# Last stage of a graph network: half-array product pairs, and the inverse deviation by square root and reciprocal

**Profiler page.** One profiled execution on the slowest core, in us unless ns is written; L12 is line 12 of the kernel. 1 busy time (PEld: TensorE's weight loads), 2 busy tenths in 40 slices (PEclk: granted clock), 3 DMA queues, 4 the chain that ended last, 5 costly groups with the idle time before them and its releaser, 6 DMA issues. The chain is left out here.

```text
span 2605.4 us, 51942 instructions
## 1 busy us (share of the span) xinstructions
PE 2258.5 (87%) x12618; PEld 1621.3 (62%) x12618; DVE 2087.0 (80%) x6508; ACT 1675.8 (64%) x3360; POOL 1571.2 (60%) x1374
## 2 busy tenths in 40 slices
PE   0898998999989989899899189999959999999993
PEld 0565665666655655666556178888856666666662
DVE  1788888898888988888888378888837888888883
ACT  0687787887788877888877156776643444444442
POOL 2565655656556556565564046666654878888884
PEclk9899999999999999999999599999979999999997
DMA  5555655555556555565556156677746566666671
GB/s 153 155 168 155 172 165 153 172 162 170 158 158 175 163 160 163 157 173 165 157 167 137 35 176 217 225 229 232 231 139 175 165 177 184 178 187 192 178 203 47
DMA packets 270565, 438.20 MB, mean 168 GB/s; under 512 B 90850, under 2 KB 106792, under 8 KB 270290
## 3 DMA queue, kind: packets, MB, share of 16 engines
q1 hardware_dynamic: 192818, 299.07, 39.0%
q0 software_dynamic: 48896, 73.00, 11.2%
q10 hardware_dynamic: 28800, 65.55, 7.0%
HBM read 280.26 MB, written 171.76 MB: 173 GB/s over the span
## 5 line engine op out<-in xcount | busy, mean ns | idle before, releaser
L573 POOL TENSOR_TENSOR r<-q,half 128x4 f32<-128x4 f32 x100 | 102.4, 1024 | 372.0 <-DVE q L947 372.0
L547 POOL DMA_INDIRECT xg<-in_x,sidx x208 | 235.6, 1132 | 101.8 <-issue 61.5
L1166 POOL DMA_INDIRECT x<-x1d,tidx x200 | 224.6, 1123 | 91.7 <-issue 70.7
L1507 POOL DMA_INDIRECT out_rows<-od,tidx x200 | 223.9, 1120 | 57.0 <-issue 56.7
L547 POOL DMA_INDIRECT xg<-in_x,didx x208 | 222.2, 1068 | 56.8 <-issue 56.8
L1494 POOL DMA_INDIRECT xg<-x,sidx x200 | 208.5, 1043 | 65.6 <-issue 60.1
L599 PE MATMUL banks<-r,w_sb 80*96 80x512 f32 (+1 forms) x500 | 243.1, 600 | 0.4 <-DVE p_s L813 0.4
L743 ACT ACTIVATE x1n<-xn,shift,r 128x160 f32<-128x160 f32 x400 | 175.4, 509 | 60.7 <-ACT outn L775 32.8
L1636 ACT ACTIVATE agg<-banks 128x192 f32<-128x192 f32 x200 | 66.2, 331 | 189.4 <-PE banks L1586 189.4
L612 PE MATMUL banks<-id_sb,z 128*96 128x128 f32 (+1 forms) x600 | 93.0, 316 | 106.1 <-DVE h_sb L894 53.2
L775 ACT ACTIVATE outn<-un,shift,r 128x160 f32<-128x160 f32 x400 | 174.6, 513 | 0.0
(11 more groups left out here) (234 smaller groups left out, 7277.5 us busy)
## 6 DMA issues: line engine op xcount, KB each, us to landing
ybc<-edge_rows SPq DMA_DIRECT2D x250, 192.0 KB, 5.2
xn<-in_x SPq DMA_DIRECT2D x100, 320.0 KB, 3.8
x<-x1n ACTq DMA_DIRECT2D x100, 320.0 KB, 3.5
out_rows<-outn ACTq DMA_DIRECT2D x100, 320.0 KB, 2.2
ybc<-edge_rows SPq DMA_DIRECT2D x100, 256.0 KB, 4.3
dline<-dst_line SPq DMA_DIRECT2D x100, 256.0 KB
self_rows<-selfo SPq DMA_DIRECT2D x50, 384.0 KB, 2.4
selfo<-self_rows SPq DMA_DIRECT2D x50, 384.0 KB, 5.7
```

The costliest lines, as they stand in the source:

```text
L547: pool.indirect_dma_start(out=xg[u][:, side * TG + t, :], out_offset=None, in_=x, in_offset=bass.IndirectOffsetOnAxis(ap=idx[:, t:t + 1], ...
L1166: pool.indirect_dma_start(out=x1, in_=x1d[u][:, t, :], in_offset=None, out_offset=bass.IndirectOffsetOnAxis(ap=tidx[u][:, t:t + 1], axis=0 ...
L1507: pool.indirect_dma_start(out=out, in_=od[u][:, t, :], in_offset=None, out_offset=bass.IndirectOffsetOnAxis(ap=tidx[u][:, t:t + 1], axis=0 ...
```

**Starting point.**

- time, median of 3 runs: 2606.59 us
- the profiled execution: its own time: 2607.23 us
- its span in the trace: 2605.4 us
- busy over the span: TensorE, VectorE, ScalarE, GpSimd: 87%, 80%, 64%, 60%
- mean granted clock of TensorE, share of full: 0.957
- busy from 2150 to 2550 us, in the last stage: TensorE, VectorE, ScalarE, GpSimd: 392.37, 344.16, 188.95, 320.98 us
- granted clock in that stretch: 1.00

**Computes.**

```python
xs = s @ W1_s / np.sqrt(MUL0)
xv = jnp.einsum('nmc,mk->nkc', v, W1_v) / np.sqrt(MUL1)
w = jax.nn.silu(edge_embed @ fc_w1 + fc_b1) @ fc_w2 + fc_b2      # 8 -> 64 -> 192 per edge
...
m0_a = w_ss * xs_e * sh0[:, None]
m1_a = (w_sv * xs_e)[:, :, None] * sh1[:, None, :]
m1_b = w_vs[:, :, None] * xv_e * sh0[:, None, None]
m0_b = w_vv * jnp.einsum('emc,ec->em', xv_e, sh1) / np.sqrt(3.0)
...
agg = jax.ops.segment_sum(msg, dst, num_segments=n) / np.sqrt(AVG_DEG)
...
scalars = jax.nn.silu(out_s[:, :MUL0])
gates = jax.nn.silu(out_s[:, MUL0:MUL0 + MUL1])
feats = jnp.concatenate([scalars, gated.reshape(n, MUL1 * 3)], axis=1)
return node_features + feats
...
x = _layernorm(x + _L1_gnn_ref(...), axis=-1)      # (x - m) / jnp.sqrt(v + eps), eps 1e-5
```

**Change tried.**

`l1_xs`, `fc2_s`, `fc2_vs` and `fc2_vv` have 64 rows of weights in place of 128 (the other 64 were zero). `fc2_s` and `fc2_vv` lie in rows 64 to 127; `fc1` writes the hidden layer into both halves. `l1_xs` and `fc2_s` are issued one after the other, likewise `fc2_vs` and `fc2_vv`, each pair of different row halves. The waits for `Ts`, `Tv` and `hid` stand ahead of `l1_xs` together; the last two products come after the second tile's sum. GpSimd's power and VectorE's addition of epsilon give way to ScalarE's square root (after the fourth copy) and VectorE's reciprocal.

```diff
@@ -38,11 +38,12 @@
     ("val_v_sv", 128, 96), ("val_v_vs", 96, 96), ("val_v_next", 96, 96), ("val_v_prev", 96, 96),
     ("out_s", 128, 96), ("out_dotv", 96, 64), ("out_vs", 96, 96),
     ("out_next", 96, 96), ("out_prev", 96, 96), ("proj_s0", 128, 64), ("proj_s1", 128, 64), ("proj_v", 96, 96),
-    ("l1_xs", 128, 128), ("l1_xv", 96, 96), ("fc1", 128, 128), ("fc2_s", 128, 128),
-    ("fc2_vs", 128, 96), ("fc2_vv", 128, 96),
+    ("l1_xs", 64, 128), ("l1_xv", 96, 96), ("fc1", 128, 128), ("fc2_s", 64, 128),
+    ("fc2_vs", 64, 96), ("fc2_vv", 64, 96),
     ("l1_s", 128, 128), ("l1_vs", 96, 96), ("l1_vv", 96, 96),
     ("self_s", 128, 96), ("self_v", 96, 96),
 ]
+HIGH = ("fc2_s", "fc2_vv")
 COL, at = {}, 0
 for _name, _rows, _cols in BLOCKS:
     COL[_name] = (at, _rows, _cols)
@@ -208,7 +209,8 @@
 
         def W(name, rows=None):
             c, r, n = COL[name]
-            return w_sb[0:rows or r, c:c + n]
+            low = 64 if name in HIGH else 0
+            return w_sb[low:low + (rows or r), c:c + n]
 
         def V(name, rows):
             return v_sb[0:rows, VCOL[name]:VCOL[name] + 1]
@@ -1430,6 +1432,7 @@
                 gates, gv = two("gates4", [P, TG, 96]), two("gv4", [P, TG, CV3])
                 uu, od = two("uu4", [P, TG, D]), two("od", [P, TG, D])
                 st, mv = two("st4", [P, TG, 6]), two("mv4", [P, TG, 2])
+                eps_col = sb("eps_col", [P, 1])
                 q, r, shift = two("q4", [P, TG]), two("r4", [P, TG]), two("shift4", [P, TG])
                 flat, group = "p t d -> p (t d)", "a p t -> (a p) t"
                 front = [psum[b] for b in range(4)]
@@ -1495,10 +1498,6 @@
                                                     in_offset=bass.IndirectOffsetOnAxis(ap=sidx[u][:, t:t + 1], axis=0)
                                                     ).then_inc(xg4[u], 16)
 
-                    def root(i, u):
-                        pool.wait_ge(s4["q"], new(i, u))
-                        pool.tensor_tensor(r[u][:], q[u][:], half[:, 0:TG], ALU.pow).then_inc(s4["rstd"], 1)
-
                     def scatter(i, u):
                         pool.wait_ge(s4["idx_ready"], new(i, u))
                         pool.wait_ge(s4["out_ready"], new(i, u))
@@ -1511,7 +1510,6 @@
                     def period(i, u):
                         at = in_turn(i, u)
                         at(GATHER, gather)
-                        at(SUM, root)
                         at(SCATTER, scatter)
 
                     pool.wait_ge(primed_4, 1)
@@ -1543,22 +1541,17 @@
                         job(2, W("fc1"), emb[u][:], "hid_ps")
 
                     def layer_1(i, u):
-                        pe.wait_ge(s4["Ts_sb"], new(i, u))
                         wait_before(pe, s4["m_vv"], i, u)
-                        job(3, W("l1_xs"), Ts[u][:], "xs_ps")
-                        pe.wait_ge(s4["Tv_sb"], new(i, u))
+                        for name in ("Ts_sb", "Tv_sb", "hid_sb"):
+                            pe.wait_ge(s4[name], new(i, u))
+                        job(3, W("l1_xs"), Ts[u][0:64, :], "xs_ps")
+                        job(1, W("fc2_s"), hid[u][64:128, :], "w_s")
                         job(0, W("l1_xv"), Tv[u][:], "xv_ps")
 
-                    def weights_s(i, u):
-                        pe.wait_ge(s4["hid_sb"], new(i, u))
-                        job(1, W("fc2_s"), hid[u][:], "w_s")
-
-                    def weights_vs(i, u):
-                        job(2, W("fc2_vs"), hid[u][:], "w_vs")
-
-                    def weights_vv(i, u):
+                    def weights_v(i, u):
                         pe.wait_ge(s4["q_s"], new(i, u))
-                        job(3, W("fc2_vv"), hid[u][:], "w_vv")
+                        job(2, W("fc2_vs"), hid[u][0:64, :], "w_vs")
+                        job(3, W("fc2_vv"), hid[u][64:128, :], "w_vv")
 
                     def message(i, u):
                         for name in ("m_s", "m_vs", "m_vv"):
@@ -1591,11 +1584,9 @@
                         at(EDGE, hidden)
                         at(NODE, message)
                         at(EDGE, layer_1)
-                        at(EDGE, weights_s)
                         at(NODE, tile, 0)
-                        at(EDGE, weights_vs)
                         at(NODE, tile, 1)
-                        at(EDGE, weights_vv)
+                        at(EDGE, weights_v)
                         at(NODE, tile, 2)
                         at(NODE, tile, 3)
 
@@ -1634,6 +1625,11 @@
                             wait_old(act, s4["o_sb"], i, u)
                         act.wait_ge(s4["agg_ps"], 8 * i + 4 * u + t + 2)
                         nc.scalar.activation(agg[u][:, t, :], psum[6 + t % 2][:, 0:MSG], ACT.Copy).then_inc(s4["agg_sb"], 1)
+
+                    def root(i, u):
+                        act.wait_ge(s4["mv"], new(i, u))
+                        wait_old(act, s4["rstd"], i, u)
+                        nc.scalar.activation(q[u][:], mv[u][:, :, 1], ACT.Sqrt, bias=eps_col[:, 0:1]).then_inc(s4["q"], 1)
 
                     def scale(i, u, m):
                         if m == 0:
@@ -1658,6 +1654,7 @@
                         at(NODE, tile, 1)
                         at(NODE, tile, 2)
                         at(NODE, tile, 3)
+                        at(SUM, root)
 
                     act.wait_ge(primed_4, 1)
                     halves(act, ITERS, SCATTER, period)
@@ -1674,6 +1671,8 @@
                                         selfo[u][:].rearrange("p t f -> p (t f)"), ALU.add).then_inc(s4["o_sb"], 1)
 
                     def shifted(i, u):
+                        dve.wait_ge(s4["q"], new(i, u))
+                        v.reciprocal(r[u][:], q[u][:]).then_inc(s4["rstd"], 1)
                         dve.wait_ge(s4["rstd"], new(i, u))
                         v.scalar_tensor_tensor(shift[u][:], mv[u][:, :, 0], -1.0, r[u][:], ALU.mult, ALU.mult).then_inc(s4["shift"], 1)
 
@@ -1720,8 +1719,6 @@
                         for t in range(TG):
                             last = v.bn_aggr(mv[u][:, t, :], st[u][:, t, :])
                         last.then_inc(s4["mv"], 1)
-                        dve.wait_ge(s4["mv"], new(i, u))
-                        v.tensor_scalar(q[u][:], mv[u][:, :, 1], EPS, None, ALU.add).then_inc(s4["q"], 1)
 
                     def outer(i, u):
                         dve.wait_ge(s4["msgs_sb"], new(i, u))
@@ -1762,6 +1759,7 @@
                         at(SCALE, indices)
                         at(NODE, target)
 
+                    v.memset(eps_col[:], EPS)
                     v.memset(emb[0][:], 0.0)
                     v.memset(emb[1][:], 0.0).then_inc(emb_zero, 1)
                     v.memset(agg[1][:], 0.0).then_inc(s4["prime"], 1)
@@ -1780,7 +1778,8 @@
 
     def blk(name):
         c, r, n = COL[name]
-        return a[:r, c:c + n]
+        low = 64 if name in HIGH else 0
+        return a[low:low + r, c:c + n]
 
     g0 = lambda n: np.asarray(w["L0_gnn_" + n])
     g1 = lambda n: np.asarray(w["L1_gnn_" + n])
@@ -1814,8 +1813,8 @@
         blk("out_prev")[c::3, nxt * 32:nxt * 32 + 32] = g0("Wv_vlin")[96:128]
         blk("proj_v")[c * 32:c * 32 + 32, c::3] = g0("Wpv")
         blk("l1_xv")[c::3, c::3] = g1("W1_v")
-        blk("fc2_vs")[:64, c::3] = g1("fc_w2")[:, 128:160]
-        blk("fc2_vv")[:64, c::3] = g1("fc_w2")[:, 160:192]
+        blk("fc2_vs")[:, c::3] = g1("fc_w2")[:, 128:160]
+        blk("fc2_vv")[:, c::3] = g1("fc_w2")[:, 160:192]
         blk("l1_vs")[c::3, c * 32:c * 32 + 32] = g1("W2_v")[64:96]
         blk("l1_vv")[c::3, :] = g1("W2_s")[64:96]
         blk("self_v")[c::3, c * 32:c * 32 + 32] = g1("Wsc_v")
@@ -1826,7 +1825,7 @@
     blk("av_s")[0::2, 64:128] = g0("Ws_val")[:64]
     for j in range(2):
         blk("l1_xs")[:64, j::2] = g1("W1_s")
-        blk("fc2_s")[:64, 1 - j::2] = g1("fc_w2")[:, 64 * j:64 * j + 64]
+        blk("fc2_s")[:, 1 - j::2] = g1("fc_w2")[:, 64 * j:64 * j + 64]
         vec[64 * j:64 * j + 64, VCOL["gamma_s2"]] = g0("gamma_s")
         vec[64 * j:64 * j + 64, VCOL["beta_s2"]] = g0("beta_s")
         vec[64 * j:64 * j + 64, VCOL["w2_s"]] = (g0("w2_ss"), g0("w2_sv"))[j]
@@ -1838,11 +1837,12 @@
     blk("out_s")[64:128, 64:96] = g0("Wv_vlin")[0:64]
     blk("proj_s0")[:64] = g0("Wps")
     blk("proj_s1")[64:] = g0("Wps")
-    blk("fc1")[:8, :64] = g1("fc_w1")
+    for j in range(2):
+        blk("fc1")[:8, 64 * j:64 * j + 64] = g1("fc_w1")
+        vec[64 * j:64 * j + 64, VCOL["b_fc1"]] = g1("fc_b1")
     blk("l1_s")[1::2, 0:96] = g1("W2_s")[:64]
     blk("l1_s")[0::2, 96:128] = g1("W2_v")[0:64]
     blk("self_s")[:64] = g1("Wsc_s")
-    vec[:64, VCOL["b_fc1"]] = g1("fc_b1")
     vec[P - 1, VCOL["last_row"]] = 1.0
     return a, vec
 
```

**Estimate beforehand.** The prediction took the last stage's loop between engines, 12.05 us per group, as the bound: +1.65 - 0.17 - 0.44 = +1.04 us per group, +52 us for 50 groups, so 2660 us, range 2625 to 2695.

**Outcome.** The kernel now needs 2.1% more time.

The kernel after took 2662.32 us (median of 4 runs) against 2606.57: 1.0213 of the time before, interval 1.0193 to 1.0233. The profiled execution has a span of 2659.1 us, 53.7 more. One of the four launches took 7815.56 us (the other three 2660.89 to 2663.53), and one of the ten with the pairs alone took 4535.71: these two slow runs are left out of the ratios.

A forecast was written before the change was run, and what follows sets the result against it.

The forecast's parts named there:

- Two loads per group, and the residual about 1.65 us later after the fourth sum copy: Last stage, ScalarE: table loads around the root delay the gates, so the residual starts about 1.65 us later per group.
- VectorE's own wait for the root is hidden: Last stage, VectorE: its wait for the square root is covered by the residual's later start; no extra time.
- Layer 1's first product starts about 1.2 us late and does not end last: Last stage, TensorE: this product, now behind hid, starts about 1.2 us late but does not end last.
- A pair of products on the two row halves saves 0.44 us: TensorE: only the low half's second pass meets the high half's first, saving 0.44 us per pair, 0.89 at best.
- the second pair's 0.44 us is gained between the first sum and the fourth copy: Last stage's sums: only the second pair lies in this stretch, so its 0.44 us shortens each group's loop.
- VectorE's addition of epsilon, taken away, gives back 0.17 us: VectorE, on the loop: removing the small addition saves an estimated 0.17 us per group.
- The sum for one round: Last stage's loop, per group: later residual, less the addition and one pair, gives +1.04 us.

The follow-up runs named there:

- the pairs alone: The kernel after, with the inverse deviation by GpSimd's power and VectorE's addition again, leaving only the paired products and their new order: 2600.46 us, 0.9975 of the kernel before.

**Why the prediction was right, and where a step of it missed.**

The main cause is the two table loads that ScalarE makes in every group, because the square root stands between two Silus. Each is 1.28 us, 50 for the root and 49 for the gates, and both lie on the loop that sets the time of the last stage: ScalarE's fourth sum copy, the gates, VectorE's first product with them (the residual), its messages, TensorE's sums, the next fourth copy. With Identity in the root's place, for which no table is loaded, and all waits kept, the kernel took 2600.28 us; with the root it took 2662.32. A round was 12.13 us without the loads and 13.39 with them, so of their 2.57 us a group 1.26 reach the time. The gates end 2.38 us later after the fourth copy with the loads (3.92 against 1.54 us), but the residual only 1.27 later (3.96 against 2.69), as VectorE was busy with its selection until then. With the root alone, without the pairs, the kernel took 2665.23.

- Two loads per group, and the residual about 1.65 us later after the fourth sum copy: right. It moved from 2.26 to 3.96 us, +1.70. Not all of that is the loads' price: with Identity and no loads it still moved to 2.69, as VectorE's reciprocal puts its shift and selection 0.44 us later. The prediction named no cost for the reciprocal; behind the loads it is hidden. The Trainium skill, "ScalarE: Activation LUTs", section "What ACT_TABLE_LOAD costs", gives about 1283 ns for the load, and the trace agrees, with 1283 in each. The page adds about 1380 ns of drain per switch; this trace has none of it, since the load from 2307.78 begins 0.02 us behind the copy and is followed by the root at 2309.07. With that drain on both switches the round would, by my estimate from the page's figure, be about 2.8 us longer than measured.
- VectorE's own wait for the root is hidden: right. VectorE waited 0.65 us for the root and then still 0.37 for the gates. With reciprocal and shift put behind the selection, so that the wait for the root was gone, the kernel took 2661.82 us.
- Layer 1's first product starts about 1.2 us late and does not end last: right. It started 5.13 us after the copy in place of 3.85, and TensorE still waited 0.89 us for VectorE before the first sum.
- A pair of products on the two row halves saves 0.44 us, as only one pass of each product meets one of the other: wrong. Both passes run side by side: in the first pair the two halves' first passes began at 2312.89 and 2312.90, their second ones at 2313.39 and 2313.43, and the next product at 2313.95. The second pair holds TensorE for 1.03 us (2304.43 to the next start at 2305.46), where two full products took 1.71 (0.85 and 0.86 to the next start): 0.68 saved.
- That the second pair's 0.44 us is gained between the first sum and the fourth copy: wrong in size, 0.12. The order gives the rest back. The kernel before had, behind its first sum at 2310.13:

```profile
2310.88 1.02 PE L1528 MATMUL banks<-hid,w_sb 128*96 128x512 f32 x2
...
2311.73 0.49 PE L1584 MATMUL banks<-msg,sel 128*128 128x192 f32 x2
...
2312.06 0.49 PE L1586 MATMUL banks<-agg,sel 128*128 128x192 f32 x2
...
2312.38 1.02 PE L1528 MATMUL banks<-hid,w_sb 128*96 128x512 f32 x2
...
2313.24 0.49 PE L1584 MATMUL banks<-msg,sel 128*128 128x192 f32 x2
...
2313.89 0.49 PE L1584 MATMUL banks<-msg,sel 128*128 128x192 f32 x2
```

There a product stood between the first and second tile and one between the second and third, and TensorE worked while the sum was copied. After, with both behind the second tile, that tile's carried product waits for the first copy and starts 0.59 us after its first one (0.33 before), the pair starts 0.52 us after that (0.32 before), and the tiles behind the pair start 0.75 us apart (0.65 before): 0.68 - 0.26 - 0.20 - 0.10 = 0.12.
- VectorE's addition of epsilon, taken away, gives back 0.17 us: undersized. From the residual to the first sum pass 4.21 us in place of 4.48, 0.27 less. Of it 0.24 lie where the addition stood: VectorE's next product begins 0.29 us after the last aggregation in place of 0.53.

The sum for one round was +1.65 - 0.17 - 0.44 = +1.04 us. Measured in one round it is +1.70 - 0.27 - 0.12 = +1.31 us, and +1.24 as the mean of 49. That gives +60.5 us in place of +52. Behind the last gates 5.8 us came back, which the prediction had not counted, and 1.0 ahead of the first: +53.7 in the span. The 5.8 go with the power that GpSimd no longer computes: 32.9 us follow the last gates in the kernel before and with the pairs alone, which have it, and 27.1 in the kernel after, with the root alone and with Identity, which have not. That 2662 us came so close to the 2660 predicted is luck: the misses of the terms (+8.5 us) and those of the two ends (-6.8) are of opposite sign.

**What to carry to other kernels.**

Before moving a small function to ScalarE, look at which functions stand before and behind it in its order: one of another table costs a load of 1.28 us on either side, less only the slack that its readers had (here 1.26 of 2.57 us a group were left), and that the engine is busy for only 188.95 of 400 us does not make it free. Price the other half of such a move too: the reciprocal that came with it delays VectorE's selection by 0.44 us when nothing hides it. A product of 64 rows was worth its form only beside its partner from the other half, and a pair needs other work in the places that its products left. Price the pair by when the next product starts.

**What the runs showed of the hardware that I had not expected.**

- Float32 products (two passes each) from the two halves of the array run side by side with both passes, though the profile counts four records: 1.03 us for a pair in place of 1.71.
- A 64-row product alone between full ones is slower than the same product with 64 rows of zeros: 1.87 us from tile to tile against 1.60 and 1.51, and 2641.33 us against 2605.41 for the kernel. The next full product starts 1.03 us after it in place of 0.85. The Trainium skill, "TensorEngine Tiling (Array Packing)", section "Key Properties", has the rule that a change of tiling mode drains TensorE. The traces with lone products of 64 and of 128 rows agree with it: those of 64 rows start 0.84 us after their tile in place of 0.75 and 0.65, and the next tile follows them 0.17 to 0.18 us later, though no run tells a drain from another cost of the form.
